# A top-k attention layer: who cuts the last pair of score tiles of a step, and when its values products run

### What does this kernel compute?

```python
def attn_block(x, wq, wk, wv, mk, mv, pre, post, wo, bo):
    ...
    k = jnp.concatenate([mk_b, k], axis=2)
    v = jnp.concatenate([mv_b, v], axis=2)
    dots = jnp.einsum('bhid,bhjd->bhij', q, k) * SCALE
    dots = jnp.einsum('bhij,hk->bkij', dots, pre)
    ...
    dots = jnp.where(causal[None, None], neg, dots)
    vk = jax.lax.top_k(dots, TOPK)[0][..., -1:]
    dots = jnp.where(dots < vk, neg, dots)
    attn = jax.nn.softmax(dots, axis=-1)
    attn = jnp.einsum('bhij,hk->bkij', attn, post)
    out = jnp.einsum('bhij,bhjd->bhid', attn, v)
    out = out.transpose(0, 2, 1, 3).reshape(b, n, INNER)
    return out @ wo + bo
...
for l in range(DEPTH):
    a = attn_block(layer_norm(x, ln1_g[l], ln1_b[l]), ...)
    x = a + x
    f = ff_block(layer_norm(x, ln2_g[l], ln2_b[l]), w1[l], b1[l], w2[l], b2[l])
    x = f + x
```

### Which lines change?

- The last pair of a step is treated as the others: GpSimd lowers its scores (`pool_below`, `pool_cut`) in slot 0 of the next step, ahead of `pool_spost` in that slot, ScalarE takes its exponentials with their sums there, and VectorE's `scalar_tensor_tensor` on it goes, with its two semaphores. Behind the last step GpSimd and ScalarE do this once more.
- The values products `av1` stand in TensorE's slots 4 and 8 in place of 2 and 6 (their copies on ScalarE in slots 6 and 10 in place of 4 and 10), and `wo1` in slot 12 in place of 10.

```diff
@@ -57,21 +57,12 @@
 
 def is_cut(n):
 
-    return TOPK < width(n % TILES) and not is_last(n)
+    return TOPK < width(n % TILES)
 
 
 def cuts(n):
 
     return sum(1 for i in range(TILES) if is_cut(i)) * (n // TILES) + sum(1 for i in range(n % TILES) if is_cut(i))
-
-
-def is_last(n):
-
-    return n % TILES >= TILES - 2
-
-
-def lates(n):
-    return 2 * (n // TILES) + max(n % TILES - (TILES - 2), 0)
 
 
 def wides(n):
@@ -144,8 +135,8 @@
 
     plan = {t: [] for t in range(TILES)}
     for n in range(4):
-        plan[2 + n // 2 * 4 + av_delay + n // 2 * av_delay].append(("av1", n))
-    plan[10].append(("wo1", 0))
+        plan[4 + n // 2 * 4 + av_delay].append(("av1", n))
+    plan[12].append(("wo1", 0))
     plan[14] += [("turn_ff", 0), ("up", 0), ("up", 1)]
     plan[16].append(("down", 0))
     for n in range(4):
@@ -309,11 +300,9 @@
         s_low = sem("s_low")
         s_e = sem("s_e")
         s_elow = sem("s_elow")
-        s_elast = sem("s_elast")
         s_thr = sem("s_thr")
         s_below = sem("s_below")
         s_cut = sem("s_cut")
-        s_sum = sem("s_sum")
         s_spost = sem("s_spost")
         s_post = sem("s_post")
         s_p = sem("s_p")
@@ -424,17 +413,8 @@
                 if n >= 0:
                     if is_low(n):
                         eng.wait_ge(s_elow, lows(n + 1))
-                    elif is_last(n):
-                        eng.wait_ge(s_elast, lates(n + 1))
                     else:
-                        eng.wait_ge(s_e, highs(n + 1) - lates(n + 1))
-
-            def summed(eng, n):
-
-                if is_last(n):
-                    eng.wait_ge(s_sum, lates(n + 1))
-                else:
-                    exp_done(eng, n)
+                        eng.wait_ge(s_e, highs(n + 1))
 
             def pe_dots(pe, s, half, h):
                 bank, full = acquire(pe, s, (f"dots{half}", h))
@@ -601,7 +581,7 @@
                     last = next((m for m in range(n - 1, -1, -1)
                                  if m % TILES >= EARLY and wides(m) == wides(n) - XS), -1)
                 if last >= 0:
-                    summed(act, last)
+                    exp_done(act, last)
                 if is_low(n):
                     act.mul(scores(n), mix_bank[k % 2][:, 0:w], -1.0).then_inc(s_x, 1)
                 else:
@@ -612,11 +592,8 @@
                     act.wait_ge(s_cut, cuts(n + 1))
                 if not is_low(n):
                     act.wait_ge(s_nmax, highs(n + 2) // 2 if n % 2 == 0 else highs(n + 1) // 2)
-                    if is_cut(n):
-                        act.activation(powers(n), scores(n), ACT.Exp, bias=column(nmax, n),
-                                       accum_out=column(total, n)).then_inc(s_e, 1)
-                        return
-                    act.activation(powers(n), scores(n), ACT.Exp, bias=column(nmax, n)).then_inc(s_elast, 1)
+                    act.activation(powers(n), scores(n), ACT.Exp, bias=column(nmax, n),
+                                   accum_out=column(total, n)).then_inc(s_e, 1)
                     return
                 act.wait_ge(s_low, lows(n + 1))
                 act.activation(powers(n), scores(n), ACT.Exp, bias=column(nmax, n), scale=-1.0,
@@ -713,7 +690,7 @@
                         if not is_low(n) and r == (TOPK * 3 // 4 if n in again else TOPK // 2):
                             dve.wait_ge(s_dve, both_at[n])
                         found = dve.max(top[:, n % TOPS, r:r + 8], remaining(n, r))
-                        if is_cut(n) and r + 8 > cut(n % TILES):
+                        if r + 8 > cut(n % TILES):
                             found.then_inc(s_thr, 1)
                         else:
                             at[n] = link(found)
@@ -726,16 +703,6 @@
                         dve_wo(dve, s - 1, 0, (s - 1) % 2)
                     for n in lowering(s, (t, r)):
                         dve_low(dve, n)
-                for n in picky:
-                    if is_cut(n):
-                        continue
-                    c = cut(n % TILES)
-                    exp_done(dve, n)
-                    dve.wait_ge(s_dve, at[n])
-                    dve.scalar_tensor_tensor(
-                        out=powers(n), in0=scores(n), scalar=top[:, n % TOPS, c:c + 1], in1=powers(n),
-                        op0=ALU.is_ge, op1=ALU.mult, accum_out=column(total, n)).then_inc(s_sum, 1)
-
             def dve_stats(dve, s, kind, source):
                 k = norms(s, kind) - 1
                 for t in range(TT):
@@ -814,8 +781,8 @@
 
             def pool_spost(pool, n):
                 if n % 2 == 0:
-                    summed(pool, n)
-                    summed(pool, n + 1)
+                    exp_done(pool, n)
+                    exp_done(pool, n + 1)
                     wait(pool, s_spost, n + 2 - TILES)
                     pair = slice(n % TILES, n % TILES + 2)
                     pool_link(pool, pool.tensor_tensor(rtotal[:, pair], total[:, pair], minus_one[:, :], ALU.pow))
@@ -906,15 +873,12 @@
                     act.wait_ge(s_zero, ZEROED)
                     for n in range(0, tiles, 2):
                         s, t = n // TILES, n % TILES
-                        if t == TILES - 2:
-                            act_exp(act, n)
-                            act_exp(act, n + 1)
                         for k in mixing(s, t):
                             act_copy(act, k)
                         if t <= SIDES_FIRST:
                             for name, k in planned(ACT_PLAN, s, t):
                                 act_side(act, s, name, k)
-                        if t and is_cut(n - 2):
+                        if n and is_cut(n - 2):
                             act_exp(act, n - 2)
                             act_exp(act, n - 1)
                         if t == TILES - 2:
@@ -930,6 +894,8 @@
                         if t > POSTS_FIRST:
                             for k in posting(s, t):
                                 act_probs(act, k)
+                    act_exp(act, tiles - 2)
+                    act_exp(act, tiles - 1)
                     act_probs(act, tiles - 2)
                     act_probs(act, tiles - 1)
                     for name, k in LAST_JOBS:
@@ -1021,14 +987,14 @@
                     pool.wait_ge(s_spread, SPREAD)
                     for s in range(STEPS):
                         for t in range(0, TILES, 2):
-                            done_now = [TILES * s + k for k in (t - 2, t - 1) if t and is_cut(k)]
-                            if t <= POSTS_FIRST:
-                                for n in posting(s, t):
-                                    pool_spost(pool, n)
+                            done_now = [n for n in (TILES * s + t - 2, TILES * s + t - 1) if n >= 0 and is_cut(n)]
                             for n in done_now:
                                 pool_below(pool, n)
                             for n in done_now:
                                 pool_cut(pool, n)
+                            if t <= POSTS_FIRST:
+                                for n in posting(s, t):
+                                    pool_spost(pool, n)
                             pool_finish(pool, s, t)
                             pool_prepare(pool, s, t)
                             for k in mixing(s, t):
@@ -1036,6 +1002,10 @@
                             if t > POSTS_FIRST:
                                 for n in posting(s, t):
                                     pool_spost(pool, n)
+                    for n in (tiles - 2, tiles - 1):
+                        pool_below(pool, n)
+                    for n in (tiles - 2, tiles - 1):
+                        pool_cut(pool, n)
                     pool_spost(pool, tiles - 2)
                     pool_spost(pool, tiles - 1)
                     pool_finish(pool, STEPS)
```

### What did one profiled run look like?

The page is one execution under the profiler, slowest core; times in us unless marked ns, Lnnn a source line. Parts: engine busy times, 40 slices in busy tenths (PEclk is TensorE's granted clock), DMA queues, the critical chain, the costliest instruction groups (busy, mean ns, idle before and its releaser), DMA issues. The chain is left out here.

```text
span 4344.0 us, 84222 instructions
## 1 busy us (share of the span) xinstructions
PE 3506.1 (81%) x19208; PEld 2599.5 (60%) x19208; DVE 3834.0 (88%) x22223; ACT 2175.1 (50%) x7514; POOL 2468.0 (57%) x4788
## 2 busy tenths in 40 slices
PE   6888888888888888888888888878788756989588
PEld 3666666666666666656666666656566535754377
DVE  6999999999999999999999999999999943359633
ACT  3555555555555555555555555555555513335142
POOL 4667666677667666776677667767776730000100
PEclk7777777777777777787778777888888857989699
DMA  3111111111111111111111111111111110000001
GB/s 95 27 27 27 27 27 27 27 27 27 27 27 28 27 27 27 27 27 27 27 27 27 27 27 27 27 27 27 27 27 27 30 43 13 17 6 1 11 11 34
DMA packets 180501, 117.23 MB, mean 27 GB/s; under 512 B 74787, under 2 KB 173734, under 8 KB 180006
## 3 DMA queue, kind: packets, MB, share of 16 engines
q1 hardware_dynamic: 179238, 111.81, 12.8%
q10 hardware_dynamic: 768, 0.03, 0.0%
HBM read 23.20 MB, written 2.62 MB: 6 GB/s over the span
## 5 line engine op out<-in xcount | busy, mean ns | idle before, releaser
L701 DVE MATCH_REPLACE8 left<-top,left 128x112 f32<-128x112 f32 (+17 forms) x5408 | 1408.5, 266 | 0.0
L715 DVE MAX8 top<-left 128x8 f32<-128x112 f32 (+18 forms) x5600 | 1367.6, 283 | 3.5
L631 ACT COPY pT<-bank 128x128 f32<-128x128 f32 (+11 forms) x1536 | 345.7, 265 | 888.7 <-PE bank L559 880.6
L559 PE MATMUL bank<-spost,e 128*128 128x128 f32 (+15 forms) x2816 | 609.0, 355 | 211.0 <-POOL spost L823 211.0
L559 PEld LDWEIGHTS bank<-spost,e 128*128 128x128 f32 (+15 forms) x2816 | 413.2, 205 | 414.7 <-POOL spost L823 252.6
L552 PE MATMUL bank<-gathered,pre 128*128 128x40 f32 (+31 forms) x2048 | 552.3, 397 | 74.1 <-DMA gathered<-dots 47.9
L806 POOL TENSOR_SCALAR below<-mixed,top 128x136 f32<-128x136 f32 (+8 forms) x576 | 567.7, 997 | 12.8 <-DVE top L715 12.8
L821 POOL TENSOR_TENSOR rtotal<-total,minus_one 128x2 f32<-128x2 f32 x512 | 387.7, 757 | 318.4 <-ACT e L616 181.3
L552 PEld LDWEIGHTS bank<-gathered,pre 128*128 128x128 f32 x2048 | 390.3, 233 | 188.5 <-issue 99.6
L823 POOL TENSOR_SCALAR spost<-post,rtotal 128x128 f32<-128x128 f32 x1024 | 395.8, 397 | 124.3 <-PE bank L559 78.4
L701 DVE MATCH_VALUE_LOAD left<-top,left 128x8 f32 x5408 | 400.0, 74 | 4.9
(11 more groups left out here) (192 smaller groups left out, 7012.0 us busy)
## 6 DMA issues: line engine op xcount, KB each, us to landing
pick<-kept SPq DMA_DIRECT2D x32, 208.0 KB
gathered<-dots SPq DMA_DIRECT2D x32, 144.0 KB
gathered<-dots SPq DMA_DIRECT2D x32, 140.0 KB
gathered<-dots SPq DMA_DIRECT2D x32, 136.0 KB
gathered<-dots SPq DMA_DIRECT2D x32, 132.0 KB
v<-in_mem_v SPq DMA_DIRECT2D x32, 128.0 KB, 2.2
gathered<-dots SPq DMA_DIRECT2D x32, 128.0 KB
ew<-in_ew SPq DMA_DIRECT2D x16, 256.0 KB
```

The costliest lines, as they stand in the source:

```text
L559: last = nc.tensor.matmul(post_bank[n % 2][base(k):base(k) + m, k * P:(k + 1) * P], powers(n)[:, j:j + m], spost[:, n % 2, :], start=True, ...
L631: last = act.copy(pT[half][k][rows, :, at:at + ROWS], post_bank[n % 2][rows, k * P:(k + 1) * P].rearrange("p (h i) -> p h i", i=ROWS))
L701: at[n] = link(dve.match_replace(to, top[:, n % TOPS, r - 8:r], remaining(n, r - 8), TAKEN))
L715: found = dve.max(top[:, n % TOPS, r:r + 8], remaining(n, r))
```

### How long did it take before?

| | us |
|---|---|
| median of 3 runs (lowest, highest) | 4343.34 (4313.88, 4349.39) |
| the profiled execution, and its span | 4346.11, 4344.0 |
| VectorE busy | 3834.0 (88%) |
| TensorE busy | 3506.1 (81%) |
| GpSimd busy | 2468.0 (57%) |
| ScalarE busy | 2175.1 (50%) |
| first and last masked sum on VectorE start at | 155.7, 3508.5 |

### Faster or slower?

The kernel now needs 5.6% more time.

| | median us | interval of the ratio to the kernel before |
|---|---|---|
| before (4 runs beside it) | 4328.61 | |
| after (4 runs) | 4572.49 (4568.88 to 4573.84) | 1.0559 [1.0529, 1.0588] |

The account below looks back on a forecast made before the run. VectorE, the busiest engine, and the loop of GpSimd, ScalarE and TensorE close behind were both taken to set the pace. A likeliest 2.4 us a step over 31 steps added about 75 us: 4418 us, range 4330 to 4485.

Parts of the forecast that it names:

- the term put at nothing: TensorE's later values products: only shifts its work behind posts that GpSimd waits for; counted as nothing.
- The wait that was forecast: VectorE at tile 6 of the next step: stalls some 7 us for GpSimd's additions, starts 4.4 us later.
- The catch-up: Loop's slack, GpSimd 2.7 us behind VectorE at feed-forward statistics: 1.2 to 4.4 us a step stays, likeliest 2.4.
- The sums taken off VectorE: Two masked sums, accumulator reads and waits for exponentials leave VectorE: 2.9 us a step, 93 us in all.

### Why was the prediction wrong?

The forecast was 4418 us, slower by some 75 us, with 4485 as the upper end. The direction held; 244 us were measured. Of the 169 us between these two costs, 76 belong to the cut on GpSimd (75 forecast, 151 measured with it alone) and 92 to the later places of the values products and the projection, which the forecast put at nothing. With the cut on GpSimd alone the kernel took 4480 us, just inside the range; the term put at nothing is what carried the time past it.

- **The main cause.** In the kernel before, the exponentials of a step's last pair were taken early, at the head of slot 30, and the masked sum came right behind the maxima. With the pair treated as the others, its exponentials stand behind GpSimd's cut and behind ScalarE's copies of the pair before, so its reciprocal sum starts 4.5 us later (10.8 in place of 6.3 us after GpSimd begins the comparison for tiles 28 and 29), and TensorE stands 4.1 us for it at the head of the next step. Everything in the fixed order behind comes later: products of the pair, values products, projection, feed-forward. With this alone the kernel took 4480 us, 151 more; VectorE met the delay there as waits for GpSimd's additions at tiles 4 and 6 of the next step, 200.9 us in all. The moved places alone cost 44 us. Both together cost 244: the projection ends at 41.7 us in place of 28.8, and VectorE, which used to arrive 2.2 us after it, waits for it 32 times, 204.9 us in all (before: once, behind the last step, 18.7), besides 122.1 us at the narrow tiles.
- **The wait that was forecast.** The forecast had VectorE reach tile 6 of the next step 4.4 us later, since tile 6 overwrites the maxima of tile 30. With the cut alone it was 4.0 us later (6.1 to 10.1). The size was right, and it was a wait that VectorE really met, but it was not alone: with sixteen tiles of maxima in place of eight it was gone, and the time fell by only 17 us (4462.56), and by 8 in the full change (4564.22). A second chain of nearly the same length, through the last pair's products to the projection, lay behind it; VectorE's waits for the projections went from 23.4 to 173.6 us as that wait went. Two parallel waits must be priced together.
- **The catch-up did not come.** The forecast took 1.2 to 4.4 us a step, likeliest 2.4, because GpSimd took up the feed-forward statistics 2.7 us after VectorE had them (the two starts that it names, 1165.3 and 1168.3, are 3.0 apart). It read this lag of GpSimd as room to catch up. In the kernel before GpSimd waited for VectorE's statistics only 9 times in all steps: it is mostly late by its own round with TensorE and ScalarE, and with the cut alone next to nothing of the delay was made good. The period grew from 107.9 to 112.1 us, 4.2 us. This step failed; without the discount, 4.4 us a step (about 136 us) would have come close to the cut's own 151. A smaller delay is made good in part: where the same reciprocal sum was held back by 2.6 us in the kernel before, the steps grew by 0.9.
- **The sums taken off VectorE.** The 2.9 us a step were counted as a gain against the wait at tile 6. VectorE then stood at tile 4 of the next step instead, which overwrites the maxima of tile 28 and so waits for the cut of tiles 28 and 29: 62.4 us in 31 steps with the cut alone, 3.05 in one of them. In the kernel before, that cut ended 4.0 us after GpSimd began it and VectorE reached tile 4 at 4.2. It had a slack of 0.3 us there, and the work taken away became idle time.
- **Nothing was counted for the later places.** The forecast held that putting the values products later only shifts TensorE's work. This is the step that failed most, and twice. Alone the later places cost 44 us. Above the late cut they cost 92 (4572 less 4480). Of that, the projection's own two slots are 31 us (4542 with it back in its old slot; VectorE's waits for it fell from 204.9 to 43.6 us, and those at the narrow tiles rose from 122.1 to 196.5). The values products' places are the other 62, of which 38 are seen as VectorE's waits for the projection and the feed-forward; the rest was not traced.
- **Not the length of GpSimd's work by itself.** The 4.0 us a step that GpSimd spends on the pair look like the price. With 8 of 280 and 288 columns cut, GpSimd was done 3.0 us earlier, but the reciprocal sum started only 0.7 to 0.8 us earlier, and the time fell by 12 to 24 us with the cut alone (12 by the medians, 24 by the ratios) and by 37 us in the full change. In one of these steps the cut scores lay ready for 1.5 us before ScalarE came to them. So the cut and ScalarE's order hold the pair back by nearly the same time, and shortening the one shows the other; these runs do not divide the 4.5 us between them. Four other GpSimd instructions of 2.5 us at this place in the kernel before, with exponentials and sums where they were, started the reciprocal sum 2.6 us later and cost 34 us.
- **What stays open.** 44 and 151 make 195, and 244 were measured. TensorE's clock is one candidate: the values products took a median of 421 ns after, and 273 before and with either part alone. Matmuls put into TensorE's wait brought their busy time from 350.4 to 291.2 us and the time down by 13 to 26 us only, and delayed the work behind them too, so the clock's share of the last 49 us is not settled. The cut was not tried with the pair's exponentials ahead of ScalarE's copies of the pair before, nor narrowed with sixteen tiles of maxima at once, which would take away both of VectorE's waits. That the late reciprocal sum carries the 151 us is argued from where the waits went, and was not shown by undoing it.

### What carries over to other kernels?

An engine that is busy 98% of a stage (VectorE 2260.3 of 2300 us before) need not set its pace alone: before pricing work taken off it, ask what it meets next, and whether that is ready earlier (here a cut that ended 0.3 us before VectorE needed it). Where fixed-order queues form a round of several engines, the price of a change is read from when the round's next link starts (here the reciprocal sum, 4.5 us later), not from the length of the moved work alone, and a lag of one engine behind another need not be slack of the round. Don't move the consumers of a late result later in the same change: alone the two parts cost 151 and 44 us, together 244. Putting the exponentials of a handed-over pair where their engine can reach them as soon as the scores are ready is what the traces suggest; it was not tried here.

### What was not expected of the hardware?

The speed of the values products depended on both parts of the change together, and not on how long TensorE had stood for the last pair, a median of 4.15 us with the cut alone and 3.8 with both parts. Yet with the cut alone the values products kept the median of 273 ns that they had before, as they did with the places moved alone; with both they fell to 421 ns, also when the projection was put back, so it is the later place of the values products that matters with the cut. Their busy time was 248.9 us before, 271.0 with the places moved, 266.3 with the cut and 350.4 with both. In one step of the changed kernel the granted clock was 0.50 to 0.61 from the last pair's products on, behind a wait of 4.11 us. In the kernel before, the same stretch had 0.93 (the number before the last two; 12 us of one step):

```profile
1252.00:1264.00 12.00, 9.07 (x115) 7.43 (x114) 11.79 (x88) 4.80 (x21) 7.59 (x17) 0.93 0.02 4
```
